# New orders of the steps on all five engines of an attention, FFN, attention, FFN kernel

**Profiler page.** How to read it: one execution, slowest core, us unless ns; L and a number is a source line. 1 busy time by engine, 2 the same in 40 slices (tenths; PEclk the granted TensorE clock), 3 DMA queues, 4 the chain that set the end, 5 groups by cost and what they waited for, 6 DMA issues and landing times.

```text
span 118.3 us, 3198 instructions; the slowest of 8 cores (116.4 to 118.3 us)
## 1 busy us (share of the span) xinstructions
PE 111.0 (94%) x1116; PEld 62.3 (53%) x1116; DVE 84.1 (71%) x340; ACT 88.4 (75%) x152; POOL 24.9 (21%) x40
## 2 busy tenths in 40 slices
PE   5999999999999999799997999999999998999980
PEld 2345762643633433343353364474577896678740
DVE  2657998522096298777177896979799999998940
ACT  4224995999999998799986898799466883595610
POOL 4263301800000004200060204002203164243300
PEclk9999995999999999999999999999999999999999
DMA  2791611063730000000000000000000000000140
GB/s 64 190 176 67 220 48 51 0 222 86 184 90 3 6 0 0 6 0 0 6 0 0 3 6 0 6 0 0 6 0 0 0 3 6 3 0 0 47 136 14
DMA packets 4852, 4.86 MB, mean 41 GB/s; under 512 B 480, under 2 KB 4576, under 8 KB 4832
## 3 DMA queue, kind: packets, MB, share of 16 engines
q1 hardware_dynamic: 4832, 4.62, 14.4%
HBM read 2.78 MB, written 1.84 MB: 39 GB/s over the span
## 4 chain that ended last, share of the span: by engine, by line
issue 38%; PE 31%; DVE 16%; POOL 6%; ACT 4%; DMA 2%; DVEq 0%; POOLq 0%
PE banks L787 4%; DVE xn L608 4%; PE banks L680 3%; PE banks L768 3%; POOL v_aug L616 3%; ACT e_buf L1031 3%; PE banks L696 2%; POOL rstd L601 2%; PE banks L817 2%; PE banks L832 2%; PE banks L839 2%; PE banks L891 2%; DMA x_all<-x 2%; DVE prob L1315 2%; DVE stats L1056 2%
## 5 line engine op out<-in xcount | busy, mean ns | idle before, releaser
L1031 ACT ACTIVATE e_buf<-banks 128x1024 f32<-128x1024 f32 x64 | 61.2, 1042 | 6.8 <-PE banks L768 6.5
L787 PE MATMUL banks<-e_buf,v_aug 128*32 128x256 f32 x512 | 34.9, 386 | 0.0
L601 POOL TENSOR_TENSOR rstd<-mean_var,minus_half 128x2 f32<-128x2 f32 (+2 forms) x18 | 12.5, 693 | 77.1 <-DVE mean_var L1063 77.1
L768 PE MATMUL banks<-q,k 32*128 32x256 f16 x256 | 21.4, 277 | 0.4 <-ACT e_buf L1031 0.3
L787 PEld LDWEIGHTS banks<-e_buf,v_aug 128*32 128x32 f32 x512 | 13.0, 109 | 12.5 <-issue 6.7
L768 PEld LDWEIGHTS banks<-q,k 32*128 32x128 f16 x256 | 6.9, 93 | 18.4 <-ACT e_buf L1031 10.9
L608 DVE TENSOR_SCALAR xn<-x_all,mean_var,rstd 128x128 f32<-128x128 f32 x32 | 12.6, 430 | 3.5 <-POOL rstd L601 3.5
L680 PE MATMUL banks<-ident,xn 128*128 128x128 f32 x32 | 7.4, 307 | 2.3 <-DVE xn L608 1.5
L1214 DVE COPY u_sb<-banks 128x512 f32<-128x512 f32 x8 | 5.4, 679 | 5.6 <-PE banks L787 5.6
L1056 DVE BATCH_NORM_STATS2 stats<-x_all 128x6 f32<-128x128 f32 x32 | 7.8, 283 | 1.1 <-DMA x_all<-x 0.9
L680 PEld LDWEIGHTS banks<-ident,xn 128*128 128x128 f32 x32 | 4.0, 150 | 5.5 <-issue 3.3
(11 more groups left out here) (151 smaller groups left out, 179.0 us busy)
## 6 DMA issues: line engine op xcount, KB each, us to landing
k<-halves_dram SPq DMA_DIRECT2D x5, 128.0 KB, 3.0
q<-halves_dram SPq DMA_DIRECT2D x5, 128.0 KB, 3.1
halves_dram<-hi SPq DMA_DIRECT2D x2, 256.0 KB, 2.3
halves_dram<-lo SPq DMA_DIRECT2D x2, 256.0 KB, 2.7
rest_in<-w_rest SPq DMA_DIRECT2D x1, 448.5 KB, 6.1
out<-x_all SPq DMA_DIRECT2D x3, 128.0 KB, 2.0
x_all<-x SPq DMA_DIRECT2D x2, 128.0 KB, 2.8
x_all<-x SPq DMA_DIRECT2D x1, 256.0 KB, 5.2
```

The source lines that it names most:

```text
L601: nc.gpsimd.tensor_tensor(rstd[:, N.i, b, tiles], mean_var[:, N.i, b, tiles, 1], minus_half[:, 0:len(ts)], ALU.pow).then_inc(N.pow_ready, 1)
L768: last = nc.tensor.matmul(s_buf[pair][:, h, r * u.width:(r + 1) * u.width], k16[own, u.b, q, (kt0 + r) * P:(kt0 + r + 1) * P], q16[own, u. ...
L787: last = nc.tensor.matmul(to[32 * h:32 * h + 32, at * u.width:(at + 1) * u.width], v_aug[:, u.b, kt, q * HQ + h, :], e_buf[:, n % E_BUFS, ...
L1031: nc.scalar.activation(e_buf[:, n % E_BUFS, 2 * pair:2 * pair + 2, :], s_buf[pair], ACT.Exp, scale=SCALE_A / SPLIT ** 2).then_inc(HA.exp_d ...
```

**Timings so far.**

| what | value |
|---|---|
| time, median of 3 runs | 120.08 us |
| profiled execution: its time, its span | 120.23 us, 118.3 us |
| spans of the 8 cores | 116.4 to 118.3 us |
| busy: PE, DVE, ACT, POOL | 111.0, 84.1, 88.4, 24.9 us |
| 30 to 45 us: PE, DVE, ACT, POOL | 14.98, 8.89, 14.43, 0.00 us of 15 |
| 60 to 75 us | 14.19, 11.93, 12.53, 4.09 us of 15 |
| 85 to 90 us | 5.00, 4.78, 2.34, 0.14 us of 5 |
| 95 to 100 us | 4.58, 4.84, 2.75, 2.37 us of 5 |
| granted TensorE clock, 15 to 30 us; elsewhere | 0.89; 1.00 |

**Task.**

```python
x = x + attn_a(layernorm(x))   # x: (16, 512, 128); 16 heads of 8; q = k; hash mask
x = x + ffn(layernorm(x))
x = x + attn_b(layernorm(x))   # one head of 128, causal
x = x + ffn(layernorm(x))

# attn_a: qk = x @ qk_w.T + qk_b; v = x @ v_w.T + v_b
#   scores = qkh @ qkh.T / sqrt(8) + where(hq[i] == hk[j], 0, -1e4); softmax(scores) @ vh
# attn_b: softmax(causal(Q @ K.T / sqrt(128))) @ V, with biases
# ffn:    xr, xk = mixes of x and x of the token before
#   sigmoid(xr @ W_r.T) * (square(relu(xk @ W_k.T)) @ W_v.T)
```

**Modification.** Only the four texts of orders change. GpSimd now has both `v_bias` steps ahead of the first `pre_bits`, `pre_bits:1` ahead of the power step of unit F1.0, and its `c_xn` additions in other places among the power steps. Steps that change their engine: `add:F1.0` from VectorE to GpSimd, `sq:F1.1` from ScalarE to GpSimd, `cv:0` from ScalarE to VectorE, `xt:F1.2` and `pt:0.0` from VectorE to ScalarE, `xt:F2.3` from ScalarE to VectorE, `add:F2.0` from GpSimd to VectorE. TensorE's text has one of its early `fill` products (products on zeros that nobody reads) fewer and one later more; the first pair now stands behind `pre_v:0` and `pre_sel:1`. The rest of TensorE's and ScalarE's texts is a like shuffle of the same steps.

```diff
 TENSOR_ORDER = """
-pre_norm:0 pre_xn:0 pre_norm:1 pre_turn:0 pre_xn:1 pre_proj:0 fill:0 pre_turn:1 pre_sel:0 fill:1 fill:2 pre_proj:1
-pair:0.0 pair:0.1 pre_v:0 pre_sel:1 pre_sel:2 pre_n2:0 pair:1.0 pair:1.1 pre_turn:2 pre_long:0 c_form pair:2.0
-pre_len:0 pair:2.1 pre_sel:3 pre_proj:2 pair:3.0 pair:3.1 pre_v:1 pv:0.0 pair:4.0 pair:4.1 evac:0 pv:0.1 store:0 pv:1.0
...
+pre_norm:0 pre_xn:0 pre_norm:1 pre_turn:0 pre_xn:1 pre_proj:0 pre_turn:1 pre_sel:0 fill:0 fill:1 pre_proj:1 pre_v:0
+pre_sel:1 pair:0.0 pair:0.1 pre_n2:0 pre_sel:2 pair:1.0 pre_long:0 c_form store:0 pair:1.1 pre_turn:2 pre_sel:3
+pair:2.0 pre_len:0 pair:2.1 pre_proj:2 pair:3.0 pre_v:1 pair:3.1 pv:0.0 pv:0.1 pair:4.0 pair:4.1 pv:1.0 pv:1.1 pv:2.0
...
 """

 VECTOR_ORDER = """
-pre_norm:0 pre_xn:0 pre_norm:1 pre_turn:0 pre_xn:1 pre_proj:0 pre_turn:1 hash_sums pre_sel:0 pre_norm:2 pre_proj:1
-pre_v:0 pre_dot:0 pre_xn:2 pre_sel:1 pre_n2:0 hash_weights pre_sel:2 pre_long:0 pre_turn:2 c_form pre_len:0 pre_bits:0
-pre_sel:3 pre_proj:2 pre_v:1 evac:0 comb:0 fold comb_total:0 pre_n2:1 pre_dot:1 comb_rec:0 comb_ctx:0 evac:1 pre_long:1
-comb_add:0 comb:1 comb_total:1 pre_len:1 comb_rec:1 pre_bits:1 comb_ctx:1 comb_add:1 f_norm:F1.0 f_aggr:F1.0 evac:2
-f_xn:F1.0 xt:F1.0 f_step:F1.0 comb:2 comb_total:2 comb_rec:2 f_mix:F1.0 comb_ctx:2 comb_add:2 evac:3 comb:3
-comb_total:3 relu:F1.0 comb_rec:3 sq:F1.0 comb_ctx:3 comb_add:3 evac:4 f_norm:F1.1 f_aggr:F1.1 f_xn:F1.1 comb:4 xt:F1.1
-f_step:F1.1 f_v:F1.0 add:F1.0 c_norm:0 comb_total:4 comb_rec:4 c_aggr:0 f_mix:F1.1 evac:5 c_xn:0 comb_ctx:4 relu:F1.1
-comb_add:4 comb:5 comb_total:5 comb_rec:5 comb_ctx:5 comb_add:5 f_norm:F1.2 f_aggr:F1.2 f_xn:F1.2 cx:0 f_v:F1.1 xt:F1.2
-add:F1.1 f_step:F1.2 f_mix:F1.2 c_norm:1 evac:6 relu:F1.2 sq:F1.2 cq:0 comb:6 comb_total:6 c_aggr:1 f_v:F1.2 c_bias:0
-add:F1.2 c_score:0.0 c_norm:2 comb_rec:6 comb_ctx:6 c_xn:1 c_aggr:2 comb_add:6 c_xn:2 c_rec:0.0 evac:7 pt:0.0
-c_score:0.1 comb:7 c_rec:0.1 comb_total:7 comb_rec:7 c_bias:1 comb_ctx:7 c_pv:0.0 comb_add:7 f_norm:F1.3 f_norm:F1.4
-f_aggr:F1.3 c_score:1.2 f_aggr:F1.4 f_xn:F1.3 c_score:1.3 f_xn:F1.4 f_step:F1.3 c_pv:0.1 f_mix:F1.3 c_bias:2
-f_norm:F2.0 c_score:2.0 f_aggr:F2.0 c_score:2.1 f_v:F1.3 c_rec:1.2 add:F1.3 f_xn:F2.0 c_norm:3 c_rec:1.3 c_aggr:3
-c_rec:2.0 f_v:F1.4 c_pv:1.2 c_rec:2.1 add:F1.4 c_xn:3 c_norm:4 f_step:F2.0 c_aggr:4 c_pv:1.3 c_pv:2.0 f_norm:F2.1
-c_xn:4 f_aggr:F2.1 f_mix:F2.0 c_bias:3 c_pv:2.1 c_score:3.2 f_norm:F2.2 f_xn:F2.1 c_bias:4 c_rec:3.2 f_aggr:F2.2
-c_score:4.3 f_xn:F2.2 f_step:F2.1 c_pv:3.2 f_mix:F2.1 f_norm:F2.3 f_step:F2.2 c_rec:4.3 f_aggr:F2.3 f_mix:F2.2 c_pv:4.3
-f_xn:F2.3 f_norm:F2.4 f_aggr:F2.4 f_v:F2.0 f_step:F2.3 f_xn:F2.4 f_mix:F2.3 f_v:F2.1 add:F2.1 f_v:F2.2 add:F2.2
-f_v:F2.3 add:F2.3 f_v:F2.4 add:F2.4
+pre_norm:0 pre_xn:0 pre_norm:1 pre_turn:0 pre_xn:1 pre_proj:0 pre_turn:1 hash_sums pre_sel:0 hash_weights pre_proj:1
+pre_v:0 pre_norm:2 pre_dot:0 pre_sel:1 pre_n2:0 pre_xn:2 pre_long:0 pre_sel:2 pre_turn:2 c_form pre_len:0 pre_bits:0
+pre_v:1 pre_sel:3 pre_proj:2 evac:0 pre_n2:1 pre_long:1 evac:1 pre_len:1 comb:0 comb_total:0 comb_rec:0 comb_ctx:0
+pre_dot:1 comb_add:0 comb:1 comb_total:1 comb_rec:1 comb_ctx:1 comb_add:1 f_norm:F1.0 pre_bits:1 f_aggr:F1.0 evac:2
+f_xn:F1.0 xt:F1.0 f_step:F1.0 comb:2 comb_total:2 comb_rec:2 evac:3 fold comb_ctx:2 f_mix:F1.0 comb_add:2 comb:3
+relu:F1.0 comb_total:3 comb_rec:3 comb_ctx:3 comb_add:3 sq:F1.0 evac:4 f_norm:F1.1 f_aggr:F1.1 f_xn:F1.1 xt:F1.1
+f_v:F1.0 f_step:F1.1 comb:4 c_norm:0 f_mix:F1.1 comb_total:4 evac:5 comb_rec:4 relu:F1.1 comb_ctx:4 comb_add:4 comb:5
+comb_total:5 comb_rec:5 c_aggr:0 comb_ctx:5 comb_add:5 f_norm:F1.2 f_aggr:F1.2 f_xn:F1.2 c_xn:0 f_step:F1.2 f_mix:F1.2
+evac:6 relu:F1.2 sq:F1.2 cx:0 comb:6 f_v:F1.1 add:F1.1 cq:0 c_norm:1 f_v:F1.2 c_aggr:1 comb_total:6 cv:0 comb_rec:6
+add:F1.2 c_norm:2 c_bias:0 c_aggr:2 comb_ctx:6 c_xn:1 comb_add:6 c_score:0.0 c_xn:2 c_rec:0.0 evac:7 c_score:0.1 comb:7
+comb_total:7 comb_rec:7 comb_ctx:7 c_rec:0.1 c_bias:1 comb_add:7 c_bias:2 f_norm:F1.3 f_norm:F1.4 f_aggr:F1.3
+c_score:1.2 f_aggr:F1.4 f_xn:F1.3 c_score:1.3 f_xn:F1.4 f_step:F1.3 c_pv:0.0 f_mix:F1.3 c_score:2.0 c_pv:0.1
+c_score:2.1 c_rec:1.2 f_norm:F2.0 f_v:F1.3 c_rec:1.3 f_aggr:F2.0 add:F1.3 f_v:F1.4 c_norm:3 add:F1.4 c_rec:2.0 c_aggr:3
+f_xn:F2.0 c_norm:4 c_pv:1.2 c_aggr:4 c_pv:1.3 c_xn:3 f_norm:F2.1 c_rec:2.1 c_xn:4 f_step:F2.0 f_aggr:F2.1 c_pv:2.0
+f_mix:F2.0 f_xn:F2.1 c_pv:2.1 c_bias:3 c_score:3.2 f_norm:F2.2 f_step:F2.1 f_aggr:F2.2 c_rec:3.2 c_bias:4 c_score:4.3
+f_xn:F2.2 f_mix:F2.1 c_pv:3.2 f_step:F2.2 f_norm:F2.3 f_aggr:F2.3 c_rec:4.3 f_mix:F2.2 f_xn:F2.3 c_pv:4.3 f_norm:F2.4
+xt:F2.3 f_aggr:F2.4 f_step:F2.3 f_v:F2.0 f_mix:F2.3 f_xn:F2.4 add:F2.0 f_v:F2.1 add:F2.1 f_v:F2.2 add:F2.2 f_v:F2.3
+add:F2.3 f_v:F2.4 add:F2.4
 """

 SCALAR_ORDER = """
-pre_norm:0 pre_xn:0 pre_norm:1 pre_turn:0 pre_xn:1 pre_proj:0 pre_sq:0 pre_sel:0 pre_proj:1 pair:0.0 pre_sq:1 pre_v:0
-pre_sel:1 pair:0.1 pre_sel:2 pair:1.0 pair:1.1 pair:2.0 pair:2.1 pre_sel:3 pair:3.0 pair:3.1 pre_proj:2 pair:4.0
...
-pair:22.0 pair:22.1 pair:23.0 f_r:F1.0 pair:23.1 pair:24.0 pair:24.1 pair:25.0 pair:25.1 sq:F1.1 f_r:F1.1 pair:26.0
-pair:26.1 pair:27.0 pair:27.1 pair:28.0 pair:28.1 pair:29.0 cv:0 pair:29.1 pair:30.0 f_r:F1.2 pair:30.1 pair:31.0
-pair:31.1 c_score:0.0 cx:1 c_score:0.1 cq:1 cv:1 cx:2 cq:2 pt:0.1 c_score:1.2 cv:2 xt:F1.3 pt:1.2 xt:F1.4 c_score:1.3
-relu:F1.3 f_r:F1.3 sq:F1.3 relu:F1.4 c_score:2.0 sq:F1.4 pt:1.3 f_r:F1.4 c_score:2.1 pt:2.0 pt:2.1 xt:F2.0 cx:3 cq:3
...
+pre_norm:0 pre_xn:0 pre_norm:1 pre_turn:0 pre_xn:1 pre_proj:0 pre_sq:0 pre_sel:0 pre_proj:1 pre_sq:1 pre_sel:1 pre_v:0
+pair:0.0 pair:0.1 pre_sel:2 pair:1.0 pair:1.1 pre_sel:3 pair:2.0 pair:2.1 pre_proj:2 pair:3.0 pair:3.1 pre_v:1 pair:4.0
...
+pair:22.1 f_r:F1.0 pair:23.0 pair:23.1 pair:24.0 pair:24.1 pair:25.0 pair:25.1 pair:26.0 f_r:F1.1 pair:26.1 pair:27.0
+pair:27.1 xt:F1.2 pair:28.0 pair:28.1 pair:29.0 pair:29.1 f_r:F1.2 pair:30.0 pair:30.1 pair:31.0 pair:31.1 c_score:0.0
+cx:1 cx:2 c_score:0.1 pt:0.0 cq:1 cv:1 cv:2 cq:2 c_score:1.2 pt:0.1 xt:F1.3 c_score:1.3 xt:F1.4 pt:1.2 relu:F1.3
+f_r:F1.3 sq:F1.3 c_score:2.0 relu:F1.4 f_r:F1.4 sq:F1.4 c_score:2.1 pt:1.3 pt:2.0 xt:F2.0 cx:3 pt:2.1 cq:3 cv:3 cx:4
...
 """

 POOL_ORDER = """
-pre_norm:0 pre_xn:0 pre_norm:1 pre_turn:0 pre_xn:1 pre_proj:0 hash_weights pads pre_norm:2 pre_bits:0 v_bias:0
-f_norm:F1.0 pre_bits:1 f_norm:F1.1 v_bias:1 c_norm:0 f_norm:F1.2 c_xn:0 c_norm:1 c_norm:2 f_norm:F1.3 f_norm:F1.4
-f_norm:F2.0 c_xn:1 c_norm:3 c_xn:2 c_norm:4 f_norm:F2.1 f_norm:F2.2 c_xn:3 c_xn:4 f_norm:F2.3 f_norm:F2.4 add:F2.0
+pre_norm:0 pre_xn:0 pre_norm:1 pre_turn:0 pre_xn:1 pre_proj:0 hash_weights pre_norm:2 pads v_bias:0 v_bias:1 pre_bits:0
+pre_bits:1 f_norm:F1.0 f_norm:F1.1 add:F1.0 c_norm:0 sq:F1.1 f_norm:F1.2 c_norm:1 c_norm:2 c_xn:0 c_xn:1 c_xn:2
+f_norm:F1.3 f_norm:F1.4 f_norm:F2.0 c_norm:3 c_norm:4 c_xn:3 f_norm:F2.1 c_xn:4 f_norm:F2.2 f_norm:F2.3 f_norm:F2.4
 """
```

**After the run.** The kernel now needs 2.3% more time.

The changed kernel takes 122.94 us (median of 4 runs, 121.98 to 123.59) against 120.02 us for the kernel before beside it (119.83 to 120.56): a ratio of 1.0228, interval 1.0162 to 1.0294. It is slower, outside the predicted range of 117.6 to 121.3 us. The profiled execution took 123.59 us.

A forecast was written before the change was run, and what follows sets the result against it. Bound: ScalarE's exponentials up to about 84 us, with TensorE nearly full beside it, then VectorE. Sum: 120.1 - 0.6 (scalings) - 0.4 (ScalarE) + 0.2 (last third) = 119.3 us, range 117.6 to 121.3 us.

The forecast's parts named there:

- the early additions: Both value-bias additions on GpSimd put early; with the product ahead of the power step, 1.68 us out of VectorE.
- The slower case: At the start, bias additions beside VectorE's preparation: ScalarE starts 1.2 us later, regains nothing, 121.3 us; slower overall had chance 0.26.
- The gain at the later scalings: Two pairs of VectorE scalings freed of GpSimd's product and addition: 1.68 us back, 0.47 us returned, net some 1.2 us.
- The half: Share of VectorE's net 1.2 us counted as shortening the run, through TensorE's wait for the scalings: 0.6 us.
- The rest of the orders: Steps changing engine: 0.4 us off ScalarE, the busiest engine, and 0.2 us lost in the last third.
- A squaring and a copy taken from ScalarE: ScalarE hands over two steps of about 0.4 us each and takes one copy of that size: 0.4 us gained.
- the moves in the last third: One lengthened scaling goes (0.3 us); VectorE takes an addition and a copy (0.8 us), gives up 0.28 us: 0.2 us lost.

**Why the prediction was wrong.**

**The main cause.** The new order of GpSimd puts a memset of 1.60 us and two additions of 1.3 us behind the power step on which VectorE's scalings for the second batch wait. The memset and the first addition run beside those scalings and block them: 3.12 us instead of 1.11 us. TensorE waits 2.0 us, its granted clock falls from 1.00 to 0.50 for 7 to 10 us on every core, and the first attention falls behind: by 30 us the slowest core has started 10 of 64 exponentials where it had started 15. With this placing alone in the kernel before, the time rose from 119.74 to 122.28 us. With it alone taken out of the changed kernel, the time was 116.86 us, 2.88 us under the kernel before measured beside it, where the changed kernel was 2.92 us over its own: 5.8 us for the placing. That it costs 2.5 us among the old orders and 5.8 us among the new ones shows that the new orders make it dearer; how is open.

**The step that failed** is the sum's treatment of the early additions as free. The prediction took them "early", out of the way of the later scalings, and booked only what that gives back. It did not ask which scalings stand at the new place. It had the price in hand (the addition of the value bias had stretched a later pair of scalings from 0.59 to 1.54 us), and it overlooked altogether that the memset moves from before to behind the power step: `pads` and `pre_norm:2` change places in the diff. The memset was no side matter: with it back alone, the changed kernel took 120.98 us, 1.2 us over the kernel before instead of 2.9 us.

**The slower case was named, but too small.** The prediction had the bias additions beside VectorE's preparation and a later first exponential, 1.2 us in all, 121.3 us, and did not follow them to TensorE's wait. It had no term for the clock, though the page before showed one core at half clock in this very stretch. Filling TensorE's gap with nine products on zeros kept the clock at 1.00 and brought the changed kernel to 120.11 us, 0.4 us over the kernel before instead of 2.9 us. So the fallen clock was worth about 2.5 us of the 5.8; the other 3.3 us came with the waits themselves. The later first exponential did no harm that shows by itself: with the early operations undone it still comes at 12.0 to 13.2 us (10.3 to 11.6 us before), and that kernel is the fastest measured.

**The gain at the later scalings was right in size.** Expected: moving a product and a bias addition of GpSimd away from two pairs of scalings gives VectorE 1.68 us back, takes 0.47 us for its own product, and half of the net 1.2 us reaches the time. With these moves alone in the kernel before, the pairs took 0.60 us, the product 1.24 us, and the time fell from 119.75 to 119.17 us, 0.6 us (0.3 to 0.9 by the interval). The half was a guess without rows behind it, so that it came out so closely is in part luck.

**The rest of the orders was mis-sized.** A squaring and a copy taken from ScalarE were booked as 0.4 us gained and the moves in the last third as 0.2 us lost, 0.8 us in all with the scalings. Without the early operations the changed kernel gained 2.9 us, which leaves some 2.3 us for what was booked as 0.2 us. On core 0, from the kernel before to that one, the stretch from the first exponential's start to the last one's end shrank from 71.9 us (10.44 to 82.35) to 68.6 us (12.44 to 81.07), and the rest, from there to the end of the span, from 34.6 to 33.0 us. Which of the reordered steps bring this was not taken apart; that it is not the move of the product and the bias addition on GpSimd is shown by the 0.6 us that these bring alone.

**How the block and the clock look in the rows.** A scaling beside the memset took 1.60 us, the memset's own length; a 16x16 operation with two SBUF inputs took 1.20 us beside an addition and 0.16 us without it. The Trainium skill, "SBUF — State Buffer", section "Who interferes with whom", says that GpSimd and a VectorE operation such as tensor_scalar in a two-port mode share one pair of ports, that whoever starts first holds it for its whole instruction and the other blocks fully, and that a VectorE operation with two inputs in SBUF contends with a GpSimd operation that reads SBUF and not with one that only writes it. The traces agree that the blocked operation ends with the one that started first, and on the block by an operation that reads; a two-input operation beside the memset stands in no row read here. With the gap filled the clock stayed at 1.00 though the products were of zeros. The Trainium skill, "TensorE: Matmul & The Clock Gate", section "What's actually happening", says that the throttled clock is the default and activity lifts it; the filled gap agrees.

**What to carry to other kernels.**

When a long GpSimd operation is moved away from one VectorE operation, ask what VectorE does where it lands: what is blocked ends only with the GpSimd operation (here 2.9 us of memset and addition made 1.11 us of scalings into 3.12 us), and TensorE pays for it if it waits for what is blocked. Look at the few places where the order of one engine changes right behind an operation that another waits for, before counting the bulk of a reordering. And add the clock to any new gap of TensorE: here a 2 us wait cost some 2.5 us more by the clock, nearly as much as all the gains of the reordering (2.9 us), and a good reordering was hidden behind three misplaced steps in one line.

**What the runs showed of the hardware.**

A GpSimd memset, which reads nothing, blocked VectorE's 128x128 scaling until it ended, so that the scaling took 1.60 us. An operation on 16x16 elements took 1.20 us instead of 0.16 us beside a 128x512 addition on GpSimd, so the length was set by the addition and not by the size of the blocked operation. A gap of 0.95 us on TensorE was followed by half clock on a core where the same kernel without the gap stayed at 1.00. Yet in the kernel before one core of eight fell to half clock (0.50 from 18 to 20 us) though TensorE was busy for 3.98 of the 4 us from 14 to 18 us. What decides this on that core stays open.
